# Eight cores, attention block with two norms and a gated mixture: even pacing of the projection matmuls and a reordered norm stage

**Profiler page.** One profiled execution on the slowest core, in us unless ns is written; L12 is line 12 of the kernel. 1 busy time (PEld: TensorE's weight loads), 2 busy tenths in 40 slices (PEclk: granted clock), 3 DMA queues, 4 the chain that ended last, 5 costly groups with the idle time before them and its releaser, 6 DMA issues.

```text
span 1844.4 us, 34395 instructions; the slowest of 8 cores (1837.6 to 1844.4 us)
## 1 busy us (share of the span) xinstructions
PE 1586.8 (86%) x11827; PEld 532.9 (29%) x12032; DVE 932.6 (51%) x1595; ACT 1178.4 (64%) x1377; POOL 80.4 (4%) x141
## 2 busy tenths in 40 slices
PE   5982799999899899999999999999989999797564
PEld 2440233333223223222322232223222322232221
DVE  1330133333645683468346834683468346825746
ACT  0000366667787789768976897689768976895030
POOL 1000012121000000000000000000000000000000
PEclk9995899999999999999999999999999999999777
DMA  9999931123132323234432132223221123113211
GB/s 148 126 119 128 207 84 44 44 87 115 47 82 91 104 70 92 82 125 138 138 125 104 70 92 81 103 70 92 82 103 69 69 81 104 47 64 120 92 46 46
DMA packets 33956, 172.11 MB, mean 93 GB/s; under 512 B 4160, under 2 KB 4160, under 8 KB 20544
## 3 DMA queue, kind: packets, MB, share of 16 engines
q0 software_dynamic: 13136, 67.12, 17.7%
q1 hardware_dynamic: 20656, 102.78, 16.5%
HBM read 178.27 MB, written 39.85 MB: 118 GB/s over the span
## 4 chain that ended last, share of the span: by engine, by line
PE 64%; DVE 12%; issue 10%; ACT 7%; DMA 4%; another core or an unknown queue 2%; DVEq 0%; ACTq 0%; POOL 0%; POOLq 0%; SPq 0%
PE psg L293 38%; PE pspv L326 11%; PE psa L310 6%; ACT pb L388 5%; PE psb L310 5%; PE psden L333 4%; DMA ws<-wsc 2%; DVE xka L542 2%; DVE xra L542 1%; DVE tb L487 1%; DVE scr L521 1%; DVE tb L490 1%; DMA ws<-wts 1%; DVE scr L535 1%
## 5 line engine op out<-in xcount | busy, mean ns | idle before, releaser
L388 ACT ACTIVATE pb<-psa 128x1024 bf16<-128x1024 f32 x512 | 525.5, 1026 | 296.6 <-PE psa L310 291.3
L388 ACT ACTIVATE pb<-psb 128x1024 bf16<-128x1024 f32 x512 | 524.6, 1025 | 0.0
L293 PE MATMUL psg<-xra,ws 128*128 128x512 bf16 x1152 | 292.7, 394 | 136.9 <-DMA ws<-wsc 53.4
L326 PE MATMUL pspv<-pb,vtb 128*32 128x512 bf16 x4096 | 319.0, 388 | 7.4 <-DVE pvs L488 7.3
L310 PE MATMUL psb<-qa,ktb 64*128 64x512 bf16 x1024 | 198.0, 381 | 24.5 <-ACT pb L388 23.5
L310 PE MATMUL psa<-qa,ktb 64*128 64x512 bf16 x1024 | 201.7, 390 | 11.3 <-ACT pb L388 6.4
L333 PE MATMUL psden<-pb,one 128*32 128x512 bf16 x2048 | 201.9, 384 | 0.0
L293 PEld LDWEIGHTS psg<-xra,ws 128*128 128x128 bf16 x1216 | 108.4, 100 | 315.5 <-issue 219.4
L487 DVE COPY tb<-psden 64x512 f32<-64x512 f32 x64 | 44.4, 693 | 243.8 <-PE psden L333 243.1
L293 PE MATMUL psg<-qa,ws 128*128 128x512 bf16 x484 | 127.3, 397 | 35.2 <-DVE mean L503 20.0
L293 PE MATMUL psg<-xka,ws 128*128 128x512 bf16 x607 | 146.8, 380 | 3.2 <-issue 2.2
(11 more groups left out here) (65 smaller groups left out, 1490.7 us busy)
## 6 DMA issues: line engine op xcount, KB each, us to landing
ws<-wsc SPq DMA_DIRECT2D x82, 1024.0 KB, 5.2
y<-xh SPq DMA_DIRECT2D x32, 512.0 KB, 5.9
outh<-outb POOLq DMA_DIRECT2D x32, 512.0 KB, 3.1
wsc<-wts POOLq DMA_DIRECT2D x7, 2048.0 KB, 128.6
xb<-xh POOLq DMA_DIRECT2D x8, 1024.0 KB, 11.5
ws<-wts POOLq DMA_DIRECT2D x4, 1024.0 KB, 29.8
kdr<-kst POOLq DMA_DIRECT2D x32, 128.0 KB, 2.1
vdr<-kst POOLq DMA_DIRECT2D x32, 128.0 KB, 2.3
```

The source lines that it names most:

```text
L293: m = e.matmul(G[b][:, :], lhsT, rhs, start=(k == 0), stop=(k == 7), skip_group_check=True)
L326: e.matmul(PV[32 * q:32 * q + 32, :], VTB[:, at:at + 32], pb(2 * b + i)[:, 512 * (q % 2):512 * (q % 2) + 512], start=(kt == 0), stop=(kt = ...
L388: e.activation(pb(2 * b + i), SC[i][:, :], AF.Exp, scale=SCALE).then_inc(s_exp, 1)
```

**Starting point.**

| what | value |
|---|---|
| median of 3 runs | 1844.82 us (1844.22 to 1846.54) |
| the profiled execution: time, span of its slowest core | 1845.89 us, 1844.4 us |
| PE matmul busy | 1586.8 us (86%) |
| ACT busy | 1178.4 us (64%) |
| DVE busy | 932.6 us (51%) |
| chain that ended last | PE 64%, DVE 12%, issue 10%, ACT 7%, DMA 4% |

**Reference program.**

```python
q, k, v = (jnp.einsum('bsm,hmd->bhsd', x, kernel[i]) for i in range(3))
attn = softmax(jnp.einsum('bhsd,bhtd->bhst', q, k) / (d * d * h))
a = jnp.einsum('bsf,fm->bsm', attn_times_v, WO[0])
x = layernorm(x + a)                            # norm 1
x_prev = x shifted by one token (zero first)
xr = mu_r * x + (1.0 - mu_r) * x_prev           # r's mixture
xk = mu_k * x + (1.0 - mu_k) * x_prev           # k's mixture
r = sigmoid(xr @ W_r.T)
k_act = square(relu(xk @ W_k.T))
x = layernorm(x + r * (k_act @ W_v.T))          # norm 2
```

**Change tried.** The plan lays each matmul of a unit's fill at a real-valued place: from unit 1 to 6 all groups of a unit are one list, spread evenly over 64 batches (from batch 2.7 of the unit on); in the last attention unit wo and the statistics take 17.5 batches and r, k, v the last 36. The sums for mean and variance are copied out of PSUM in the evacuation of their groups instead of in a later step. Norm steps centre and scale, and the difference of neighbouring tokens, work on two chunks (128x1024) at once, in place; the centring of all chunks precedes the first scaling. Differences go to OUTB and stay there, so all of r's mixture is made ahead of k's; r's first group waits chunk by chunk, k's groups for the last chunk of their own mixture. Gate steps on ScalarE are spread from r's first group to v's last. The work of the matmuls and exponentials is the same.

```diff
--- before.py
+++ after.py
@@ -20,21 +20,25 @@
 YS = 516
 BT = 64
 NA = NU * BT
+LAG = 2.7
 SCALE = 1.0 / 65536.0
 EPS = 1e-5
 WK, WV, WQ, WO, FR, FK, FV = range(7)
 MAT = {"kk0": WK, "kv0": WV, "kk": WK, "kv": WV, "q": WQ, "wo": WO, "r": FR, "k": FK, "v": FV}
 
 
-def spread(fill, groups, start, end):
+def lay(fill, groups, start, end):
 
     total = 8 * len(groups)
-    for b in range(start, end):
-        lo, hi = total * (b - start) // (end - start), total * (b + 1 - start) // (end - start)
-        for g in range(lo // 8, (hi + 7) // 8):
-            k0, k1 = max(lo, 8 * g) - 8 * g, min(hi, 8 * g + 8) - 8 * g
-            if k1 > k0:
-                fill.setdefault(b, []).append((groups[g], k0, k1))
+    at = lambda i: int(start + (end - start) * i / total)
+    for n, g in enumerate(groups):
+        k0 = 0
+        while k0 < 8:
+            k1 = k0 + 1
+            while k1 < 8 and at(8 * n + k1) == at(8 * n + k0):
+                k1 += 1
+            fill.setdefault(at(8 * n + k0), []).append((g, k0, k1))
+            k0 = k1
 
 
 def kv_groups(names, tb):
@@ -54,50 +58,61 @@
     for tb in range(NT):
         k, v = kv_groups(("kk", "kv"), tb)
         first += k + v
-    spread(fill, first, 0, BT + 8)
-
-    def tokens(p, ln, start, count):
-        todo = [("st", p, ln)]
-        for op in range(0, 8, 2):
-            todo += [("centre", p, ln, op), ("scale", p, ln, op)]
-            if ln == 1:
-                todo += [("diff", p, op), ("mixr", p, op), ("mixk", p, op)]
-        for i, t in enumerate(todo):
-            vec.setdefault(start + i * count // len(todo), []).append(t)
-        act.setdefault(start, []).append(("rstd", p, ln))
+    lay(fill, first, 0, BT + 8)
 
     for u in range(1, NU + 1):
         p, base = u - 1, u * BT
+        start = base + (8 if u == 1 else LAG)
         wo = [("wo", p, oc) for oc in range(8)]
         st1 = [("m1", p), ("s1", p)]
-        st2 = [("m2", p), ("s2", p)]
         if p:
             wo[1:1] = [("m2", p - 1), ("s2", p - 1)]
         q = [("q", u + 1, oc) for oc in range(8)]
         rkv = [(n, p, oc) for n in "rkv" for oc in range(8)]
-        if u < NU:
-            a = base + (8 if u == 1 else 4)
-            spread(fill, wo, a, a + 14)
-            if u < NU - 1:
-                spread(fill, q[:1], a + 14, a + 15)
-            spread(fill, st1, a + 15, a + 17)
-            if u < NU - 1:
-                spread(fill, q[1:], a + 17, a + 33)
-            spread(fill, rkv, a + 33, base + BT + (4 if u < NU - 1 else 0))
-            if p:
-                tokens(p - 1, 2, a + 4, 12)
-            tokens(p, 1, a + 17, 16)
+        if u < NU - 1:
+            lay(fill, wo + q[:1] + st1 + q[1:] + rkv, start, base + BT + LAG)
+        elif u < NU:
+            lay(fill, wo + st1, start, start + 17.5)
+            lay(fill, rkv, start + 28, base + BT)
         else:
-            a = base + 3
-            spread(fill, wo, a, a + 10)
-            tokens(p - 1, 2, a + 2, 8)
-            spread(fill, st1, a + 11, a + 13)
-            tokens(p, 1, a + 13, 1)
-            spread(fill, rkv, a + 14, a + 38)
-            spread(fill, st2, a + 39, a + 41)
-            tokens(p, 2, a + 41, 1)
-    end = max(max(fill), max(vec)) + 1
-    done = {g: b for b in fill for g, k0, k1 in fill[b] if k1 == 8}
+            lay(fill, wo, base + 3, base + 13)
+            lay(fill, st1, base + 14, base + 16)
+            lay(fill, rkv, base + 17, base + 41)
+            lay(fill, [("m2", p), ("s2", p)], base + 42, base + 44)
+    begun, done = {}, {}
+    for b in sorted(fill):
+        for g, k0, k1 in fill[b]:
+            begun.setdefault(g, b)
+            done[g] = b
+
+    def tokens(todo, start, end):
+        for i, t in enumerate(todo):
+            vec.setdefault(start + i * (end + 1 - start) // len(todo), []).append(t)
+
+    for p in range(NU):
+        pairs = range(0, 8, 2)
+        at = done["s1", p]
+        act.setdefault(at + 1, []).append(("rstd", p, 1))
+        todo = [("centre", p, 1, op) for op in pairs]
+        for op in pairs:
+            todo += [("scale", p, 1, op), ("diff", p, op), ("mixr", p, op)]
+        if p < NU - 1:
+            tokens(todo[:4], at, at + 1)
+            tokens(todo[4:], at + 2, begun["r", p, 0])
+            tokens([("mixk", p, op) for op in pairs], begun["r", p, 0] + 1, begun["r", p, 0] + 4)
+        else:
+            tokens(todo[:4], at, at)
+            tokens(todo[4:], at + 1, at + 1)
+            tokens([("mixk", p, op) for op in pairs], at + 1, at + 1)
+        at = done["s2", p]
+        act.setdefault(at + 1, []).append(("rstd", p, 2))
+        todo = [("scale", p, 2, op) for op in pairs]
+        if p < NU - 1:
+            tokens([("centre", p, 2, op) for op in pairs], at + 1, at + 2)
+            tokens(todo, at + 3, at + 9 if p < NU - 2 else at + 6)
+        else:
+            tokens([("centre", p, 2, op) for op in pairs], at, at)
+            tokens(todo, at + 1, at + 1)
     for u in range(NU):
         for hp in range(NHP):
             b = u * BT + 8 * hp + 8
@@ -105,14 +120,14 @@
             vec.setdefault(b, []).insert(0, ("fin", u, hp))
             vec.setdefault(b + 2, []).insert(0, ("ao", u, hp))
     for p in range(NU):
-        b = 0
+        first, last = done["r", p, 0], done["v", p, 7]
         for oc in range(8):
-            at = done["r", p, oc]
-            act.setdefault(at, []).append(("gate_e", p, oc))
-            for step in ("gate_l", "gate_x"):
-                b = max(b, at + (at < NA)) + (1 if b >= at + 1 and at < NA else 0)
+            act.setdefault(done["r", p, oc], []).append(("gate_e", p, oc))
+            for i, step in enumerate(("gate_l", "gate_x")):
+                b = max(first + 1 + (2 * oc + i) * (last - 2 - first) // 16, done["r", p, oc] + (p < NU - 1))
+                assert b <= done["v", p, oc] - (p < NU - 1)
                 act.setdefault(b, []).append((step, p, oc))
-            assert b <= done["v", p, oc]
+    end = max(max(fill), max(vec), max(act)) + 1
     return pre, fill, vec, act, end
 
 
@@ -224,6 +239,10 @@
         y1 = lambda j, back=0: Y1[:, j * YS + 4 - back:j * YS + 4 - back + QT]
         pb = lambda i: PB[:, (i % 4) * 1024:(i % 4) * 1024 + 1024]
         bank = lambda g: G[BANK[g]][:, :]
+        pair_of = lambda ln, j, back=0: (
+            bass.AP(Y1, j * YS + 4 - back, [[NCH * YS, 128], [YS, 2], [1, QT]]) if ln == 1 else
+            bass.AP(OUTB, j * QT, [[NCH * QT, 128], [QT, 2], [1, QT]]))
+        twice = lambda t: bass.AP(t, 0, [[QT, 128], [0, 2], [1, QT]])
         x_tile = lambda u: bass.AP(xh, u * 128 * NCH * QT, [[NCH * QT, 128], [1, NCH * QT]])
         half_of = lambda t, m, h: bass.AP(t, (2 * m + h) * 128 * 4096, [[4096, 128], [1, 4096]])
         XBUF = {"xra": XRA, "xb": XB, "xka": XKA, "rg": RG}
@@ -262,8 +281,8 @@
                         e.wait_ge(s_dve, T.of("dve", "sq1", g[1], 7))
                     elif kind == "m2" or kind == "s2":
                         e.wait_ge(s_dve, T.of("dve", "sq2", g[1], 7))
-                    elif kind == "r" or kind == "k":
-                        e.wait_ge(s_dve, T.of("dve", "mixed", g[1]))
+                    elif kind == "k":
+                        e.wait_ge(s_dve, T.of("dve", "mixk", g[1], 7))
                     elif kind == "v":
                         e.wait_ge(s_dve, T.of("dve", "kact", g[1], 7))
                 for k in range(k0, k1):
@@ -290,6 +309,8 @@
                             rhs = ch(XKA, k)
                         else:
                             rhs = ch(XRA, k)
+                    if kind == "r" and g[2] == 0:
+                        e.wait_ge(s_dve, T.of("dve", "mixr", g[1], k))
                     m = e.matmul(G[b][:, :], lhsT, rhs, start=(k == 0), stop=(k == 7),
                                  skip_group_check=True)
                 if k1 == 8:
@@ -365,8 +386,7 @@
                 elif what == "gate_e":
                     p, oc = a
                     e.wait_ge(s_group, T.of("group", "r", p, oc))
-                    if p and oc % 2 == 0:
-                        e.wait_ge(s_out[oc // 2], 16 * p)
+                    e.wait_ge(s_dve, T.of("dve", "mixk", p, oc))
                     e.activation(ch(OUTB, oc), bank(("r", p, oc)), AF.Exp,
                                  scale=-1.0).then_inc(s_act, T.inc("act", "gate_e", p, oc))
                 elif what == "gate_l":
@@ -418,9 +438,20 @@
             def evacuate(g):
 
                 kind = g[0]
-                if kind in ("m1", "s1", "m2", "s2", "r"):
+                if kind == "r":
                     return
                 e.wait_ge(s_group, T.of("group", *g))
+                if kind in ("m1", "m2"):
+                    e.wait_ge(s_dve, T.now("dve"))
+                    e.tensor_copy(MEAN[:, :], bank(g)).then_inc(s_dve, T.inc("dve", "ev", *g))
+                    own("ev", *g)
+                    e.tensor_tensor(VAR[:, :], MEAN[:, :], MEAN[:, :], ALU.mult
```

(64 more changed lines are left out.)

**Predicted.** TensorE was taken to set the pace in the attention units, 20 us of each unit's 184 being stalls. 65 us over seven units plus the tail's 6 and 2 sum to 73, some lost to ScalarE jitter: 1773 us, 1747 to 1805.

**Outcome.** Faster: a run takes 3.1% less time than it did.

| what | before | after |
|---|---|---|
| time | 1844.5 us | 1786.2 us (the profiled execution; the ratio to before is 0.9686, 95% interval 0.9662 to 0.9709: about 58 us less) |
| span of the slowest core | 1844.4 us | 1784.6 us |
| PE, ACT, DVE busy | 1586.8, 1178.4, 932.6 us | 1571.6, 1181.5, 927.2 us |
| start of the last attention batch's first exponential | 1694.2 us | 1642.6 us |
| from there to the end of the span | 150.2 us | 142.0 us |

The engines do the same work as before; 51.6 of the 59.8 us of span were gone when the last attention batch began, 8.2 us were won in the tail. (A die at a lower clock lengthened some of the runs; the ratios leave those out.)

The account below looks back on a forecast made before the run.

Parts of the forecast that it names:

- the tail: After the attention units: r's first group ends some 6 us sooner; paired steps and centring beside the deviation's logarithm save 2 more.
- q's stage: Batches with q's groups, VectorE busy 7.70 of 8 us: about 8 us lost per unit, about 5 come back.
- the passage from k to v: In the attention units: most of the rest of the missing 20 us per unit, which the change leaves.
- reading the statistics at once: Statistics' bank in a unit: late reading costs about 6 us (3.4 us wait, then slower clock); some 5 return.
- the forecast's own prices: In the attention units: scores, values and denominators take 1.30 us of a batch, a projection matmul 0.23 us.
- The number of units: Attention units: 10 us gained per unit, 65 over seven units, since the first has no m2.

**Why the forecast held, and which of its steps did not.**

The change made the kernel 58 us faster (ratio 0.9686, 0.9662 to 0.9709), inside the range that had been forecast (1747 to 1805 us) and 13 us short of its middle, 1773. That TensorE's stops in the attention units are what the change removes was right, and so were the sizes of the terms for the statistics and the tail. That the sum came so near is partly luck: q's stage (the batches with seven of q's groups) was booked at 5 us in each of seven units and gave about 1 us in each of units 2 to 6, and the passage from k to v, which was booked at nothing, gave about 14 us in all.

**Main cause: two blocks at one place.** Some 31 of the 58 us come from the batches behind the statistics of norm 2 (in the changed kernel itself batches 8 to 12 of units 2 to 7 are 34 us shorter together, moved matmuls taken out). In the kernel before TensorE waited there 3.4 us for the bank that VectorE read late, and ScalarE waited 4.0 us for the variance with the exponentials behind it; the stop took TensorE's granted clock to 0.50 for some 6 us. The change takes both away: it reads the sums at once, its last sum ends two batches earlier in the unit (batch 6 instead of 8, where VectorE has a head pair's end to do first), and ScalarE's steps for the deviation come a batch after it. Taking one away alone shows it: with the early reading alone the kernel before fell by 9 us only, with ScalarE's steps put two batches later alone it rose by 0.2%, with both it fell by 31 us (0.9831, 0.9816 to 0.9847), and the four batches went from about 16 to 11 us. In the changed kernel itself neither block was put back. The forecast gave 5 us per unit for "reading the statistics at once". The size was nearly right (4.7 to 6.4 in units 2 to 7 without moved matmuls, 5.7 on average), the cause half of it: it took the wait that the profile named for the only one, and didn't ask what ScalarE, in the same batch, was waiting for. ScalarE's line shows it (4.01 us for var). The Trainium skill, in "TensorE: Matmul & The Clock Gate", section "Step-by-step: what each phase is for", says "PE is the *only* engine that reorders"; the trace agrees, as ScalarE's exponentials of the next batch stood behind the deviation's steps for 2.5 us in the run with the early reading alone.

**The passage from k to v.** The forecast said that the change leaves it. It gave 13 to 15 us: 3 us in each of units 2 to 6. v's first group needs the last squares of k, 2.3 us of VectorE behind k's last group. In the kernel before both stood in one batch; in the change k's last group ends at batch 54 and v begins at 55, and the scores, values and denominators of a batch (1.3 us) lie between them, so that the wait is 0.9 us. The same two matmuls moved in the kernel before gave 14 us (0.9925, 0.9909 to 0.9941), and moved back in the changed kernel cost 13 us (ratio 0.9757 in place of 0.9686). Even pacing did this only by where its edges fell. In the units next to the ends (1 and 7) they fell the other way: in the kernel before v began one batch behind k's end there, and TensorE waited 1.2 and 0.9 us; the change puts v's first matmuls into the batch of k's last, and the wait is 2.2 us in both. Batches 52 to 56 take 13.0 and 14.6 us there (13.0 to 13.8 and 13.0 to 14.6 over the cores) where the other units' take 11.3. PE's time line at v's first matmuls in unit 7, the kernel before, then the kernel after:

```profile
1671.11 1.67 PE L293 MATMUL psg<-xra,ws 128*128 128x512 bf16 x7 [0.92 <-DVE xra L415]
...
1613.16 0.38 PE L314 MATMUL psg<-xra,ws 128*128 128x512 bf16 x1 [2.22 <-DVE xra L435]
```

No run moved these two edges.

**q's stage.** The forecast took 8 us of this stage as lost, since VectorE is busy there for 7.70 of 8 us, and had 5 us per unit coming back from a fuller stage. This step failed: TensorE hardly waited for VectorE there. In batches 20 to 36 of unit 5 of the kernel before its waits sum to 3.0 us, more of them for ScalarE's exponentials than for VectorE (total, number of waits, longest):

```profile
PE psb L310 <- ACT pb L388: 1.7, 5, 0.5
...
PE pspv L326 <- DVE pvs L488: 0.5, 2, 0.3
```

At the forecast's own prices (1.30 us for a batch's fixed part, 0.23 for a matmul) these batches lost 5.1 us before (39.7 us for 34.6 of work) and 4.1 after (45.1 for 41.0, with 28 matmuls more): about 1 us came back, not 5. A busy engine was booked as one that is waited for, and the whole shortfall of the stage as one that a fuller stage repays. A pace of 5.5 in place of 3.5 to 6.2 (8 in three batches) gave nothing to be seen over a unit: outside of the two places the batches' time, less the moved matmuls, changed by -0.6 to +0.5 us in units 2 to 6, and by nothing on average. Even pacing alone was not run; this rests on the batch times.

**The number of units.** The forecast took 65 us in seven units, 10 in each but the first, which has no statistics of norm 2 in it. Units 2 to 6 gave 9 us each (184.2 to 175.4 on average, 44 us), unit 1 gave 3.0 and unit 7 3.6, 51 us in all. Unit 7 has no q groups, so the 5 us for q's stage had nothing to come from there; r, k and v take its last 33 batches in the changed plan (not 36, as was said of the change). And there the change made a stop of its own: without q's group between them, m1 follows wo at once and waits for the last square, as PE's time line and the stretch behind it show:

```profile
1516.00 1.86 PE L314 MATMUL psg<-rg,avg 128*128 128x512 bf16 x4 [2.62 <-DVE xka L425]
```

```profile
1518.00:1522.00 4.00, 3.67 (x20) 1.04 (x18) 0.00 (x0) 1.94 (x2) 0.00 (x0) 0.50 0.20 82
```

Batches 16 to 20 of unit 7 went from 11.3 to 16.0 us (13.2 to 14.8 on the other cores). Units 1 and 7 account for 8 of the 14 us that the term was too large, the other five for 6. In the median of the eight cores units 2 to 6 gave 42 us together, unit 1 1.4 and unit 7 7.2.

**The tail.** 8 us were forecast for r's earlier start and the steps on chunk pairs; 8.2 were measured on the slowest cores, 6.4 in the median of the eight. The first matmul of r starts 9.7 us after PE fell idle, and r's waits sum to 17.9 us, where one wait took 27.5 us. Norm steps on chunk pairs are a small part of it: a step on two chunks took 1.22 us where two steps took 1.37, and VectorE's busy time went from 932.6 to 927.2 us.

Added up, 31 for the two blocks, 14 for the passage and 8 for the tail make 53 of the 58 us by separate runs and the trace. No run has all three, and the other 5 us were not told apart.

**What to carry to other kernels.**

When a place stops two engines at once, removing the wait that the profile puts first may only show the next: list what every engine waits for in that stretch, and above all what an in-order engine has placed ahead of work that others need. In a pipeline that mixes two streams, put a dependent passage (end of a group, latency of another engine, start of the next) across the edge where the other stream's work stands; moving two matmuls in five units was worth 0.75% of the kernel before here. Before booking a busy engine as a brake, look for the waits on it. Before crediting an even pace, take the moved work out of each stretch at its price and see what is left.

**What the runs showed of the hardware.**

The same stop of TensorE costs its clock in one unit and not in the next. In the run with the early reading alone TensorE waited 2.3 us at the passage from k to v in units 4 and 6, with the same instructions around it. The stretches there, two of unit 4 and then four of unit 6 (the granted clock is the third figure from the end):

```profile
1122.00:1124.00 2.00, 0.00 (x0) 0.00 (x0) 1.94 (x4) 0.88 (x2) 0.00 (x0) 1.00 0.49 82
1124.00:1126.00 2.00, 1.76 (x18) 0.56 (x20) 0.55 (x1) 0.83 (x1) 0.00 (x0) 1.00 1.05 442
...
1486.00:1488.00 2.00, 0.10 (x1) 0.13 (x2) 2.00 (x4) 0.68 (x2) 0.00 (x0) 1.00 0.53 131
1488.00:1490.00 2.00, 1.85 (x13) 0.42 (x16) 0.35 (x1) 0.86 (x1) 0.00 (x0) 0.63 0.93 393
1490.00:1492.00 2.00, 2.00 (x12) 0.47 (x5) 0.00 (x0) 1.08 (x2) 0.00 (x0) 0.52 0.00 0
1492.00:1494.00 2.00, 2.00 (x20) 0.50 (x18) 0.69 (x1) 0.74 (x1) 0.00 (x0) 1.00 0.03 8
```

Unit 4 kept the 2.4 GHz level and took 13.5 us for batches 56 to 60, unit 6 fell to the 1.2 GHz level and took 15.1: 1.6 us more for the same stop. So the price of this stop is its wait, and in some units 1.6 us more. What decides between the two was not found. The Trainium skill, "TensorE: Matmul & The Clock Gate", section "What's actually happening", says that "the default state is throttled, and activity releases the throttle"; the rows agree that a stop lowers the clock and that work brings it back, and show in addition that equal stops may end differently.
